# Two-layer gated cross-attention block on 8 cores: the head up to the first SwiGLU product, written in another order

## The chip, the cores and the metric

One Trainium2 chip; all 8 cores run the same program, each on its own 256 of the 2048 rows of x (4 sequences of 512, two cores to a sequence). The metric is the device time of the slowest core in microseconds; smaller is better.

## The reference, cut to what matters

```python
x = x + jnp.tanh(g_xattn[0]) * _L0_xattn_ref(_layernorm(x), ctx_1024, Wq, bq, Wk, bk)      # head
x = x + jnp.tanh(g_ffn[0])   * _L0_ffn_ref(_layernorm(x), w_gate_up, w_down)               # SwiGLU
x = x + jnp.tanh(g_xattn[1]) * _L1_xattn_ref(_layernorm(x), ctx_1024, Wq, Wk, Wv, Wo, gq, gk)
x = x + jnp.tanh(g_ffn[1])   * _L1_ffn_ref(_layernorm(x), gate_w, w1, b1, w2, b2, ...)     # experts
# _L0_xattn_ref: the context attends to itself, the result mixes the columns of the normed x
query, key = ctx @ Wq.T + bq, ctx @ Wk.T + bk
x_m = einsum('bln,bmn->blm', teacher_logits, softmax(query @ key.T))
# _L0_ffn_ref
gate, up = split(h @ w_gate_up.T); out = (silu(gate) * up) @ w_down.T
# _L1_xattn_ref: k and v come from the context alone (k is normed per head by its mean square)
```

All is fp32. The keys (K) and values (V) of the second attention depend on the context alone, so their products can stand anywhere ahead of it.

## The kernel before

Every product is done in three: each operand is split into a high half of a short fp32 form (`fp32r`) and a low half, the rest; high by high, high by low and low by high are added up in PSUM (`three`, lines 131 to 135). So each weight tile of 128x1024 that SyncE loads into one of 3 slots of `RAW` has a high half made by ScalarE (`tile_hi`, line 274) and a low half made by VectorE or GpSimd (`tile_lo`, line 279; the table `LO_ON_VECTOR` says which), both kept in a ring of 4. What comes out of PSUM and is multiplied again is split in the same way: ScalarE copies the high half, VectorE subtracts it.

The order of every engine's work is written out by hand; the engines meet at semaphores. There is no loop over rows outside: the 256 rows of a core are T = 2 tiles of 128, the 512 context rows are SC = 4.

The head, the part up to the first SwiGLU product, does this: TensorE warms up with products of the identity (`keep_warm`), then forms transposed queries and keys of the context (line 1027; ScalarE line 557 and VectorE line 765 split them), then four 128x512 tiles of scores (12 products on `QKh`, `QKl`), whose softmax is line 772 (maximum, VectorE), line 562 (exponential with row sums, ScalarE), lines 775 and 777 (reciprocal and scaling, VectorE). TensorE transposes the probabilities (line 1045; split at lines 570 and 784). Beside this the core's rows of x are normed: `ln_stats` on VectorE, `ln_rsqrt` on GpSimd, `ln_scale` on VectorE (line 312), transposes on TensorE (line 318), split at lines 329 and 334. The mix (24 products on `XTh`, `XTl`, `APTh`, `APTl`) and `residual` (line 793) end the first attention, and a second layer norm of the same kind gives the SwiGLU's input.

Between these steps TensorE does tasks of the second attention: `("V", q, t)` and `("K", q, t)` are quad q (4 heads) of the values or keys for context tile t, 6 products of 128x512 each (`kv_tensor`; ScalarE `kv_scalar`, VectorE `kv_vector`). `HEAD_FILL` puts V of quad 0, then K of quad 0, then V of quad 1 into the head. Keys are also squared (`k_square`, line 376), summed (line 387) and scaled on GpSimd (`k_scale`, lines 402, 404 and 407). In the SwiGLU, `SWIGLU_FILL` puts such tasks between the blocks g (gate, 24 products of 128x256), u (up, 24) and d (down, 12 of 128x512) of its 8 groups. In the head TensorE has 12 products for queries and keys, 12 for scores, 24 each for V0, the mix, K0 and V1: 120 of 128x512, and 32 transposes.

The lines that matter for the steps: `HEAD_FILL` and `KV_BANK` set order and PSUM bank of the tasks, `TILES` the order in which weight tiles are loaded, `EVAC_ORDER` what ScalarE, VectorE and GpSimd do for each block of the SwiGLU, where `("split", tile)` stands for the high and low half of the tile that takes this tile's place in the ring.

## Time and profile before

| | us |
|---|---|
| two timed runs | 334.63 and 357.44 (median 346.04) |
| profiled execution, slowest core | 334.69 |
| its span (core 4; all cores 331.3 to 333.0) | 333.0 |
| around the span (334.69 less 333.0) | 1.69 |
| first SwiGLU product on core 4, from the span's start | 45.99 |
| TensorE busy (share of the span) | 316.0 (95%) |
| VectorE, ScalarE, GpSimd busy | 232.9, 215.6, 153.1 |

The times of the table are of one profiled execution, taken on the slowest core, but for the first row. "Busy" for TensorE is from the start of a product to its modelled end, so products that follow each other overlap in it, and 95% is not 95% of its peak; the start-to-start distance of two products says what one costs.

### The profile page before, as it was taken

To read this page: it belongs to the slowest core of one execution; us is meant where nothing else is said; L and a number is where in the kernel's file an instruction comes from. 1 tells how busy PE (TensorE), PEld (TensorE's weight loads), DVE (VectorE), ACT (ScalarE), POOL (GpSimd) and SP (SyncE) were. 2 spreads that over 40 slices of the span, in tenths; PEclk is the share of its full clock that TensorE was granted. 3 is DMA by queue.
4 is the path that set the end of the run, shared out by engine and by line. 5 is a ranking of instruction groups with operands and counts; after the bars stand their busy time and mean duration, and the time that the engine had idled before them with its cause. 6 is when DMAs were issued, how large, how long until landed. Compare 5 with 4: busy or idle time off the path is not lost.

```text
span 333.0 us, 5464 instructions; the slowest of 8 cores (331.3 to 333.0 us)
## 1 busy us (share of the span) xinstructions
PE 316.0 (95%) x2001; PEld 281.2 (84%) x2001; DVE 232.9 (70%) x406; ACT 215.6 (65%) x369; POOL 153.1 (46%) x129
## 2 busy tenths in 40 slices
PE   7499989999999999989799999999999979999996
PEld 6388779989889889877689999998888869999895
DVE  2688567745744645786788887898998555966754
ACT  2375574875775775657766786787767537866641
POOL 2125574279179479384341544634413442444320
PEclk9789999999999999999999999999999999999999
DMA  5611413645446436332310303213100414565601
GB/s 179 232 63 18 174 65 126 192 127 189 132 122 189 135 121 203 122 125 66 126 54 12 90 38 127 65 66 125 40 26 0 138 55 132 184 196 193 212 35 63
DMA packets 11296, 37.92 MB, mean 114 GB/s; under 512 B 1515, under 2 KB 1771, under 8 KB 11270
## 3 DMA queue, kind: packets, MB, share of 16 engines
q1 hardware_dynamic: 11270, 37.58, 35.5%
q8 instruction: 16, 0.26, 0.3%
q14 instruction: 10, 0.08, 0.1%
HBM read 37.05 MB, written 0.52 MB: 113 GB/s over the span
## 4 chain that ended last, share of the span: by engine, by line
PE 71%; DVE 9%; POOL 8%; ACT 6%; issue 2%; DMA 2%; SPq 1%; ACTq 0%
PE PS L133 21%; PE PS L134 21%; PE PS L135 21%; PE PS L1136 4%; POOL WORK L407 3%; POOL RK L404 3%; DMA RAW<-wkv 2%; DVE XN L887 2%; PE PS L348 2%; ACT W_hi L274 1%; POOL W_lo L279 1%; POOL SSK L402 1%; DVE XN L312 1%; ACT PS L642 1%; DVE ST L299 1%
## 5 line engine op out<-in xcount | busy, mean ns | idle before, releaser
L279 POOL TENSOR_TENSOR W_lo<-RAW,W_hi 128x1024 fp32r<-128x1024 f32 x38 | 92.9, 2449 | 77.4 <-ACT W_hi L274 77.3
L274 ACT ACTIVATE W_hi<-RAW 128x1024 fp32r<-128x1024 f32 x68 | 71.4, 1054 | 15.3 <-PE PS L135 7.2
L133 PE MATMUL PS<-XTh,W_hi 128*128 128x256 f32 x208 | 59.2, 284 | 0.0
L135 PE MATMUL PS<-XTh,W_lo 128*128 128x256 f32 x208 | 58.8, 283 | 0.0
L134 PE MATMUL PS<-XTl,W_hi 128*128 128x256 f32 x208 | 58.8, 283 | 0.0
L279 DVE TENSOR_TENSOR W_lo<-RAW,W_hi 128x1024 fp32r<-128x1024 f32 x30 | 43.0, 1435 | 17.4 <-ACT W_hi L274 17.0
L134 PEld LDWEIGHTS PS<-XTl,W_hi 128*128 128x128 f32 x208 | 39.8, 192 | 0.6
L133 PEld LDWEIGHTS PS<-XTh,W_hi 128*128 128x128 f32 x208 | 39.8, 191 | 0.6
L135 PEld LDWEIGHTS PS<-XTh,W_lo 128*128 128x128 f32 x208 | 39.8, 192 | 0.0
L133 PE MATMUL PS<-W_hi,CTX_OR_PROBS 128*128 128x512 f32 x64 | 26.4, 412 | 5.9 <-DVE W_lo L279 4.2
L642 ACT ACTIVATE PS<-PS,NB,RQ 128x512 f32<-128x512 f32 x32 | 23.9, 747 | 10.2 <-DVE NB L876 10.2
L133 PE MATMUL PS<-W_hi,KT 128*128 128x512 f32 (+1 forms) x74 | 28.9, 390 | 0.0
L134 PE MATMUL PS<-W_lo,KT 128*128 128x512 f32 (+1 forms) x74 | 28.6, 387 | 0.0
L135 PE MATMUL PS<-W_hi,KT 128*128 128x512 f32 (+1 forms) x74 | 28.4, 384 | 0.0
L134 PE MATMUL PS<-W_lo,CTX_OR_PROBS 128*128 128x512 f32 x64 | 25.5, 399 | 0.0
L135 PE MATMUL PS<-W_hi,CTX_OR_PROBS 128*128 128x512 f32 x64 | 25.5, 399 | 0.0
L887 DVE TENSOR_SCALAR XN<-PS,RSUM 128x512 f32<-128x512 f32 x32 | 24.0, 751 | 1.1
L892 DVE TENSOR_TENSOR CTX_OR_PROBS<-PS,CTX_OR_PROBS 128x512 fp32r<-128x512 f32 x32 | 21.9, 685 | 4.2 <-ACT CTX_OR_PROBS L679 4.2
L870 DVE TENSOR_REDUCE NMAX<-PS 128x1 f32<-128x512 f32 x32 | 21.8, 681 | 0.0
L387 DVE TENSOR_REDUCE SSK<-SQ 128x4 f32<-128x512 f32 x16 | 11.0, 686 | 14.1 <-ACT SQ L376 14.1
L1136 PE MATMUL PS<-IDENT,XN 128*128 128x128 f32 x128 | 18.1, 276 | 2.5 <-DVE XN L887 2.5
L500 POOL TENSOR_SCALAR VQ<-VQ 128x4 f32<-128x4 f32 x8 | 1.8, 227 | 40.2 <-DVE VQ L860 40.2
(165 smaller groups left out, 792.4 us busy)
## 6 DMA issues: line engine op xcount, KB each, us to landing
RAW<-wb SPq DMA_DIRECT2D x24, 512.0 KB, 4.3
RAW<-wd SPq DMA_DIRECT2D x20, 512.0 KB, 4.1
RAW<-wc SPq DMA_DIRECT2D x16, 512.0 KB, 4.0
RAW<-wkv SPq DMA_DIRECT2D x8, 512.0 KB, 4.5
RAW<-ctx_t SPq DMA_DIRECT2D x2, 256.0 KB, 3.6
X<-x SPq DMA_DIRECT2D x1, 512.0 KB, 7.0
RAW<-wa SPq DMA_DIRECT2D x1, 256.0 KB, 3.3
out<-X SPq DMA_DIRECT2D x1, 256.0 KB, 2.2
```

The costliest lines, as they stand in the source:

```text
L133: nc.tensor.matmul(out, a_hi, b_hi, start=first, stop=False)
L134: nc.tensor.matmul(out, a_hi, b_lo, start=False, stop=False)
L135: return nc.tensor.matmul(out, a_lo, b_hi, start=False, stop=last)
L274: nc.scalar.activation(W_hi[:, i % RING, :], RAW[:, slot, :], ACT.Copy).then_inc(w_hi, 1)
L279: ops.tensor_tensor(W_lo[:, i % RING, :], RAW[:, raw_of(i)[0], :], f32(W_hi[:, i % RING, :]), ALU.subtract).then_inc(w_lo[LO_ON_VECTOR[i]], 1)
L387: nc.vector.tensor_reduce(SSK[:, t, :], SQ.rearrange("p (h d) -> p h d", h=4), AX_X, ALU.add).then_inc(k_sum, 1)
L404: nc.gpsimd.tensor_tensor(RK[:, t, :], SSK[:, t, :], NHALF[:, 0:4], ALU.pow).then_inc(k_rms, 1)
L642: nc.scalar.activation(PS[:, S_BANK + t, :], PS[:, S_BANK + t, :], ACT.Exp, bias=NB[:, t:t + 1], scale=RQ[:, h // 2 % 2, h % 2, t:t + 1], ...
L870: nc.vector.tensor_reduce(NMAX[:, t:t + 1], PS[:, S_BANK + t, :], AX_X, ALU.max, negate=True).then_inc(c_max, 1)
L887: nc.vector.tensor_scalar(P32[:, t, :], PS[:, S_BANK + t, :], RSUM[:, t:t + 1], None, ALU.mult).then_inc(c_nrm, 1)
L892: nc.vector.tensor_tensor(CP[:, 1, half], PS[:, T_BANK + j, :], f32(CP[:, 0, half]), ALU.subtract).then_inc(c_t_lo, 1)
L1136: last = nc.tensor.transpose(PS[:, T_BANK + j, c * N + t * P:c * N + (t + 1) * P], P32[:, t, (2 * j + c) * P:(2 * j + c + 1) * P], IDENT[: ...
```

## The change

The head is written in another order on all engines.

- TensorE: 9 warming products in place of 7. The 6 products of the queries come first, then the 6 of the keys, so the queries leave PSUM while the keys are made. The scores go in three rounds (high by high, low by high, high by low) over the four tiles. Then V of quad 0 (4 tasks), the transposed probabilities, V of quad 1 tasks 0 and 1 (their products with high halves of the weights first), the layer norm's transposes, the mix (in rounds as the scores; in PSUM banks 4 and 5), V of quad 1 tasks 2 and 3, and K of quad 0 tasks 0 and 1 with a transposed row tile ahead of each. K of quad 0 tasks 2 and 3 now stand in the SwiGLU, between g and u of group 0.
- Tasks use PSUM banks 0 to 3 in the head, where they used 2 and 3 (and 0 once).
- x is loaded in two halves, behind the first and the second weight tile; the small `COLS` (biases, gates) stands ahead of the first weight tile. The weight tiles come as V0, V1, K0.
- ScalarE does the first layer norm's scaling (x times 1/sigma, plus a shift that GpSimd works out: `ln_scale_first`, `ln_minus_mean`), and takes exponentials, copies of V and this scaling in turn.
- VectorE takes softmax steps, low halves of V and layer norm steps in turn.
- Low halves: V0 and g of group 0 go from VectorE to GpSimd, V1 and u of group 1 from GpSimd to VectorE. GpSimd waits for the second layer norm's scaling before u of group 0.
- In the SwiGLU the splits of the tiles that follow K0, g0 and u0 come in one row ahead of u0.

```diff
-WARM_UP, KEEP_WARM = 7, (6, 5)
+WARM_UP, KEEP_WARM = 9, (6, 5)
...
+    ("g", 0): [("K", 0, 2), ("K", 0, 3)],
...
+for _block in (("g", 0), ("u", 0)):
+    EVAC_ORDER.remove(("split", _block))
...
+HEAD_FILL = [("V", 0, t) for t in range(4)] + [("V", 1, t) for t in range(4)] + [("K", 0, 0), ("K", 0, 1)]
+HEAD_BANKS = [0, 1, 2, 3, 0, 1, 2, 3, 0, 1]
...
-TILES = [("V", 0), ("K", 0), ("V", 1)] + SWIGLU_TILES + [("V", 2), ("Wq", 0), ("V", 3)] + ATTENTION_TILES + EXPERT_TILES
+TILES = [("V", 0), ("V", 1), ("K", 0)] + [x for x in SWIGLU_TILES if x != ("K", 0)] + [("V", 2), ("Wq", 0), ("V", 3)] + ATTENTION_TILES + EXPERT_TILES
...
-LO_ON_VECTOR = [tile[0] in ("g", "d", "w2") or tile in (("V", 0), ("K", 1), ("K", 2), ("V", 2)) for tile in TILES]
+LO_ON_VECTOR = [tile[0] in ("g", "d", "w2") and tile != ("g", 0) or tile in (("V", 1), ("K", 1), ("K", 2), ("V", 2), ("u", 1)) for tile in TILES]
...
-        LN_BANKS = [[0, 1], [4, 5], [4, 5], [4, 5]]
+        MIX_BANK = 4
+        LN_BANKS = [[2, 3], [6, 7], [4, 5], [4, 5]]
...
+        def ln_minus_mean(pool, t):
+
+            pool.wait_ge(ln_rstd, t + 1)
+            nc.gpsimd.tensor_scalar(SHIFT[:, t:t + 1], MV[:, t, 0:1], RSTD[:, t:t + 1], -1.0, ALU.mult,
+                                    ALU.mult).then_inc(ln_shift, 1)
+
+        def ln_scale_first(act, t):
+
+            act.wait_ge(ln_shift, t + 1)
+            nc.scalar.activation(XN[:, t, :], X[:, t, :], ACT.Identity, bias=SHIFT[:, t:t + 1],
+                                 scale=RSTD[:, t:t + 1]).then_inc(ln_xn, 1)
...
-                sp.dma_start(X[:, :, :], x_in.rearrange("(t p) d -> p t d", p=P)).then_inc(x_ld, 16)
                 sp.dma_start(COLS[:, :], cols_in).then_inc(cols_ld, 16)
                 for i, tile in enumerate(TILES):
                     if i == 1:
+                        sp.dma_start(X[:, 0, :], x_in[0:P, :]).then_inc(x_ld[0], 16)
                         sp.wait_ge(ctx_lo, CC)
                     if i == 2:
+                        sp.dma_start(X[:, 1, :], x_in[P:2 * P, :]).then_inc(x_ld[1], 16)
...
-                ln_rsqrt(pool, 0)
-                for i in range(RING):
-                    if not LO_ON_VECTOR[i]:
-                        tile_lo(pool, nc.gpsimd, i)
+                tile_lo(pool, nc.gpsimd, 0)
+                ln_rsqrt(pool, 0, 0)
+                ln_minus_mean(pool, 0)
+                ln_rsqrt(pool, 0, 1)
+                ln_minus_mean(pool, 1)
+                tile_lo(pool, nc.gpsimd, 2)
+                tile_lo(pool, nc.gpsimd, 3)
+                ln_rsqrt(pool, 1, 0)
+                ln_rsqrt(pool, 1, 1)
+                pool.wait_ge(ln_xn, T * 2)
                 tile_after(("V", 0))
-                ln_rsqrt(pool, 1)
-                tile_after(("K", 0))
-                for t in range(SC):
-                    k_scale(pool, 0, t)
+                k_scale(pool, 0, 0)
+                k_scale(pool, 0, 1)
                 tile_after(("V", 1))
...
+                attention_exp(0)
+                attention_exp(1)
+                ln_scale_first(act, 0)
+                attention_exp(2)
+                kv_scalar(act, ("V", 0, 0))
+                attention_exp(3)
+                kv_scalar(act, ("V", 0, 1))
+                tile_hi(act, 1)
+                attention_hi(0)
+                kv_scalar(act, ("V", 0, 2))
+                attention_hi(1)
+                kv_scalar(act, ("V", 0, 3))
+                ln_scale_first(act, 1)
+                attention_hi(2)
+                attention_hi(3)
...
+                    attention_max(t)
+                    if t == 0:
+                        dve.wait_ge(x_ld[0], 16)
+                        ln_stats(dve, 0, 0)
+                for t in range(3):
+                    attention_norm(t)
+                kv_vector(dve, ("V", 0, 0))
+                attention_norm(3)
+                kv_vector(dve, ("V", 0, 1))
+                dve.wait_ge(x_ld[1], 16)
+                ln_stats(dve, 0, 1)
+                tile_lo(dve, nc.vector, 1)
+                kv_vector(dve, ("V", 0, 2))
+                kv_vector(dve, ("V", 0, 3))
+                for c in range(SC):
+                    attention_lo(c)
...
+                residual(0, a_o_mm, 1, 0, a_acc, MIX_BANK)
+                dve.wait_ge(a_acc, 1)
+                ln_stats(dve, 1, 0)
+                kv_vector(dve, ("V", 1, 0))
+                kv_vector(dve, ("V", 1, 1))
+                residual(1, a_o_mm, 2, 0, a_acc, MIX_BANK)
+                dve.wait_ge(a_acc, 2)
+                ln_stats(dve, 1, 1)
+                ln_scale(dve, 1, 0)
+                kv_vector(dve, ("V", 1, 2))
+                ln_scale(dve, 1, 1)
+                kv_vector(dve, ("V", 1, 3))
+                ln_lo_part(dve, 1, 0)
+                ln_lo_part(dve, 1, 1)
+                kv_vector(dve, ("K", 0, 0))
+                kv_vector(dve, ("K", 0, 1))
                 lo_after(dve, nc.vector, ("V", 0))
-
-                def residual(t, done, value, gate, acc):
-
-                    dve.wait_ge(done, value)
-                    nc.vector.scalar_tensor_tensor(X[:, t, :], PS[:, t, :], TG[:, gate:gate + 1], X[:, t, :], ALU.mult,
-                                                   ALU.add).then_inc(acc, 1)
-
-                dve.wait_ge(tanh_done, 1)
-                for t in range(T):
-                    residual(t, a_o_mm, t + 1, 0, a_acc)
-                    dve.wait_ge(a_acc, t + 1)
-                    ln_stats(dve, 1, t)
-                for t in range(T):
-                    ln_scale(dve, 1, t)
-                for task in HEAD_FILL[3][:2]:
-                    kv_vector(dve, task)
-                for t in range(T):
-                    ln_lo_part(dve, 1, t)
-                for task in HEAD_FILL[4][:2]:
-                    kv_vector(dve, task)
-                lo_after(dve, nc.vector, ("K", 0))
-                for task in HEAD_FILL[3][2:] + HEAD_FILL[4][2:]:
-                    kv_vector(dve, task)
                 lo_after(dve, nc.vector, ("V", 1))
...
+                for j in range(2):
+                    for sem_, value, w, rows, c in ((ctx_hi, 1, WAh, CTh, 0), (wa_lo, 1, WAl, CTh, 0), (ctx_hi, 2, WAh, CTh, 1),
+                                                    (wa_lo, 1, WAl, CTh, 1), (ctx_lo, 1, WAh, CTl, 0), (ctx_lo, 2, WAh, CTl, 1)):
                         pe.wait_ge(sem_, value)
-                        if c == 0:
+                        if sem_ is ctx_hi:
                             pe.wait_ge(wa_hi, 1)
-                        for j in range(2):
-                            last = nc.tensor.matmul(PS[:, A_QK_BANK[j], :], w[:, c, j * P:(j + 1) * P], rows[:, c, :],
-                                                    start=c == 0 and sem_ is ctx_hi, stop=c == CC - 1 and sem_ is ctx_lo)
-                            if c == CC - 1 and sem_ is ctx_lo:
-                                last.then_inc(a_qk_mm, 1)
-                kv_tensor(pe, HEAD_FILL[0][0])
-                pe.wait_ge(a_qk_lo, 2)
+                        last = nc.tensor.matmul(PS[:, A_QK_BANK[j], :], w[:, c, j * P:(j + 1) * P], rows[:, c, :],
+                                                start=c == 0 and sem_ is ctx_hi, stop=c == CC - 1 and sem_ is ctx_lo)
+                    last.then_inc(a_qk_mm, 1)
+                for q, k in ((QKh, QKh), (QKl, QKh), (QKh, QKl)):
+                    if q is k:
+                        pe.wait_ge(a_qk_hi, 2)
+                    else:
+                        pe.wait_ge(a_qk_lo, 1 if q is QKl else 2)
+                    for t in range(SC):
+                        last = nc.tensor.matmul(PS[:, 4 + t, :], q[:, 0, t * P:(t + 1) * P], k[:, 1, :], start=q is k, stop=k is QKl)
+                        if k is QKl:
+                            last.then_inc(a_e_mm, 1)
                 for t in range(SC):
-                    rows = slice(t * P, (t + 1) * P)
-                    three(nc, PS[:, 4 + t, :], QKh[:, 0, rows], QKl[:, 0, rows], QKh[:, 1, :], QKl[:, 1, :], True,
-                          True).then_inc(a_e_mm, 1)
-                pe.wait_ge(kv_free[0], 1)
-                for t in range(T):
-                    ln_transpose(pe, 0, t)
-                for task in HEAD_FILL[1]:
-                    kv_tensor(pe, task)
-                pe.wait_ge(a_nrm, SC)
+                    kv_tensor(pe, ("V", 0, t))
...
+                for t in range(2):
+                    pe.wait_ge(kv_free[t], 1)
+                    kv_products(pe, ("V", 1, t), (0, 1))
+                for t in range(2):
+                    kv_products(pe, ("V", 1, t), (2,)).then_inc(kv_mm, 1)
...
+                    for x, a in ((XTh, APTh), (XTh, APTl), (XTl, APTh)):
+                        if x is XTl:
+                            pe.wait_ge(ln_lo, t + 1)
+                        for c in range(DC):
+                            if t == 0 and a is APTh and x is XTh:
+                                pe.wait_ge(a_t_hi, c + 1)
+                            if t == 0 and c == 0 and a is APTh and x is XTh:
+                                pe.wait_ge(a_t_lo, 1)
+                            if t == 1 and c == 0 and a is APTh and x is XTh:
+                                pe.wait_ge(a_t_lo, 2)
+                            if t == 0 and a is APTl:
+                                pe.wait_ge(a_t_lo, c + 1)
+                            last = nc.tensor.matmul(PS[:, MIX_BANK + t, :], x[:, c, rows], a[:, c, :],
+                                                    start=c == 0 and x is XTh and a is APTh, stop=c == DC - 1 and x is XTl)
                     last.then_inc(a_o_mm, 1)
-                for task in HEAD_FILL[3]:
-                    kv_tensor(pe, task)
-                for t in range(T):
-                    ln_transpose(pe, 1, t)
-                for task in HEAD_FILL[4]:
-                    kv_tensor(pe, task)
+                kv_tensor(pe, ("V", 1, 2))
+                kv_tensor(pe, ("V", 1, 3))
+                for bank in range(T):
+                    pe.wait_ge(a_t_lo, SC)
+                    ln_transpose(pe, 1, bank)
+                    kv_tensor(pe, ("K", 0, bank))```

The order of instructions, as written, at three places. ScalarE, from the queries' split on; before: `KT<-PS,COLS` is the split of queries and keys, `WORK,SUMS<-PS,NMAX` the exponentials, `V<-PS` a value's high half, `KT<-PS` the transposed probabilities, `XTh<-PS` the layer norm's.

```order
L274 ACTIVATE W_hi<-RAW 128x1024
L557 ACTIVATE KT<-PS,COLS 128x512 x2
L368 ACTIVATE V<-PS 128x512
L274 ACTIVATE W_hi<-RAW 128x1024
L562 ACTIVATE WORK,SUMS<-PS,NMAX 128x512 x4
L329 ACTIVATE XTh<-PS 128x4x128 x2
L368 ACTIVATE V<-PS 128x512 x2
L570 ACTIVATE KT<-PS 128x512 x4
```

ScalarE, the same place, now:

```order
L596 ACTIVATE KT<-PS,COLS 128x512 x2
L281 ACTIVATE W_hi<-RAW 128x1024
L601 ACTIVATE WORK,SUMS<-PS,NMAX 128x512 x2
L326 ACTIVATE XN<-X,SHIFT,RSTD 128x512
L601 ACTIVATE WORK,SUMS<-PS,NMAX 128x512
L401 ACTIVATE V<-PS 128x512
L601 ACTIVATE WORK,SUMS<-PS,NMAX 128x512
L401 ACTIVATE V<-PS 128x512
L281 ACTIVATE W_hi<-RAW 128x1024
L606 ACTIVATE KT<-PS 128x512
L401 ACTIVATE V<-PS 128x512
L606 ACTIVATE KT<-PS 128x512
```

The weight tile's high half has moved from ahead of the queries to behind them, the layer norm's scaling (`XN<-X,SHIFT,RSTD`) is new on this engine, and the exponentials are no longer in one row. TensorE, from the scores (`PS<-KT`) to the mix (`PS<-KT,XTh`), now (`PS<-W_hi,CTX_OR_PROBS` are products of values and keys, `PS<-IDENT,WORK` and `PS<-IDENT,XN` transposes):

```order
L1095 MATMUL PS<-KT 128x512 x12
L368 MATMUL PS<-W_hi,CTX_OR_PROBS 128x512 x4
L368 MATMUL PS<-W_lo,CTX_OR_PROBS 128x512 x2
L368 MATMUL PS<-W_hi,CTX_OR_PROBS 128x512 x4
L368 MATMUL PS<-W_lo,CTX_OR_PROBS 128x512 x2
L368 MATMUL PS<-W_hi,CTX_OR_PROBS 128x512 x4
L368 MATMUL PS<-W_lo,CTX_OR_PROBS 128x512 x2
L368 MATMUL PS<-W_hi,CTX_OR_PROBS 128x512 x4
L368 MATMUL PS<-W_lo,CTX_OR_PROBS 128x512 x2
L1104 MATMUL PS<-IDENT,WORK 128x128 x16
L368 MATMUL PS<-W_hi,CTX_OR_PROBS 128x512 x8
L368 MATMUL PS<-W_lo,CTX_OR_PROBS 128x512 x4
```

Before, 6 products of one value task stood ahead of the scores and 12 between them and the transposed probabilities; now none stand ahead and 24 between, with 12 of the next quad behind the transposes. VectorE, where the SwiGLU begins, now (`SSK<-SQ` are the keys' sums, `PS<-WORK,PS` is silu(gate) times up of group 0):

```order
L353 TENSOR_TENSOR XTl<-PS,XTh 128x4x128 x2
L420 TENSOR_REDUCE SSK<-SQ 128x4 x2
L286 TENSOR_TENSOR W_lo<-RAW,W_hi 128x1024
L420 TENSOR_REDUCE SSK<-SQ 128x4 x2
L286 TENSOR_TENSOR W_lo<-RAW,W_hi 128x1024 x3
L890 TENSOR_TENSOR PS<-WORK,PS 128x512
```

The three low halves (u of group 1, d of group 0, g of group 2) now stand ahead of group 0's product of silu and up; before, one stood there and the others came behind.

## Rows read from the trace of the kernel before

**Rows 1.** The page, part 2: granted TensorE clock in 40 slices of 8.3 us.
```profile
PEclk9789999999999999999999999999999999999999
```

**Rows 2.** The cores: span and mean granted clock.
```profile
core 4: 333.0 us, clock 0.990
...
core 6: 331.3 us, clock 0.995
```

**Rows 3.** Timeline, TensorE: first SwiGLU product on core 6; first g0, u0 on core 4.
```profile
44.28 0.28 PE L133 MATMUL PS<-XTh,W_hi 128*128 128x256 f32 x1
...
45.99 0.28 PE L133 MATMUL PS<-XTh,W_hi 128*128 128x256 f32 x1
...
48.84 0.28 PE L133 MATMUL PS<-XTh,W_hi 128*128 128x256 f32 x1
```

**Rows 4.** Windows: stretch, length, busy of five engines, then clock, DMA share, GB/s.
```profile
12.00:13.00 1.00, 0.16 (x1) 0.16 (x1) 1.00 (x3) 0.68 (x2) 0.00 (x0) 0.54 0.45 184
...
18.00:19.00 1.00, 1.00 (x4) 0.75 (x4) 0.63 (x1) 0.59 (x2) 1.00 (x1) 0.55 0.00 0
...
40.00:50.00 10.00, 8.27 (x52) 7.05 (x51) 6.96 (x10) 8.09 (x14) 7.75 (x10) 1.00 0.16 54
```

**Rows 5.** Timeline of TensorE in the head: start, length, what; in brackets idle before, releaser.
```profile
5.62 3.02 PE L1027 MATMUL PS<-CTX_OR_PROBS,KT 128*128 128x512 f32 x12 [0.59 <-ACT CTX_OR_PROBS L551]
12.84 0.80 PE L133 MATMUL PS<-W_hi,CTX_OR_PROBS 128*128 128x512 f32 x1 [4.21 <-DVE W_lo L279]
...
13.86 0.63 PE L135 MATMUL PS<-W_hi,CTX_OR_PROBS 128*128 128x512 f32 x1
14.29 0.63 PE L133 MATMUL PS<-W_hi,CTX_OR_PROBS 128*128 128x512 f32 x1
...
23.53 1.91 PE L1045 MATMUL PS<-IDENT,WORK 128*128 128x128 f32 x16
25.20 0.48 PE L133 MATMUL PS<-W_hi,CTX_OR_PROBS 128*128 128x512 f32 x1
...
25.98 0.39 PE L133 MATMUL PS<-W_hi,CTX_OR_PROBS 128*128 128x512 f32 x1
...
26.66 0.39 PE L133 MATMUL PS<-KT,XTh 128*128 128x512 f32 x1
...
43.05 0.50 PE L133 MATMUL PS<-W_hi,CTX_OR_PROBS 128*128 128x512 f32 x1 [1.73 <-DVE V L396]
```

**Rows 6.** Timeline, 9 to 11 us: first uses of x, `COLS`, V0; 1/sigma on GpSimd.
```profile
9.18 0.69 DVE L299 BATCH_NORM_STATS2 ST<-X 128x6 f32<-128x512 f32 x1 [2.29 <-DMA X<-x]
9.36 0.21 ACT L553 ACTIVATE TG<-COLS 128x4 f32<-128x4 f32 x1 [3.27 <-DMA COLS<-cols]
...
10.48 1.06 ACT L274 ACTIVATE W_hi<-RAW 128x1024 fp32r<-128x1024 f32 x1 [0.91 <-DMA RAW<-wkv]
10.48 0.57 POOL L308 TENSOR_TENSOR RSTD<-VE,NHALF 128x1 f32<-128x1 f32 x1
```

**Rows 7.** Timeline of ScalarE and VectorE in the head, 11 to 27 us.
```profile
11.44 1.25 ACT L557 ACTIVATE KT<-PS,COLS 128x512 fp32r<-128x512 f32 x2
...
19.38 1.39 DVE L772 TENSOR_REDUCE NMAX<-PS 128x1 f32<-128x512 f32 x2 [0.32 <-PE PS L135]
...
20.10 0.69 ACT L562 ACTIVATE WORK<-PS,NMAX 128x512 f32<-128x512 f32 x1 [0.23 <-DVE NMAX L772]
...
22.65 0.49 DVE L777 TENSOR_SCALAR WORK<-WORK,RSUM 128x512 f32<-128x512 f32 x1
...
24.23 2.06 ACT L570 ACTIVATE KT<-PS 128x512 fp32r<-128x512 f32 x4
24.25 1.27 DVE L396 TENSOR_TENSOR V<-PS,V 128x512 fp32r<-128x512 f32 x2
```

**Rows 8.** Timeline of GpSimd and VectorE at two-operand work on SBUF.
```profile
51.20 2.40 POOL L279 TENSOR_TENSOR W_lo<-RAW,W_hi 128x1024 fp32r<-128x1024 f32 x1
51.23 3.45 DVE L279 TENSOR_TENSOR W_lo<-RAW,W_hi 128x1024 fp32r<-128x1024 f32 x1 [2.01 <-ACT W_hi L274]
```

135 lines of the change are left out of this document (65 added, 70 removed).

## The prediction

> **What bounds the kernel now.** I read the granted clock by slices first, then the cores, then the timeline of TensorE up to the first SwiGLU product, and last that of the engines that TensorE waits for. The clock is full in all slices but the first three [rows 1], so whatever the clock costs, it costs in the head. For the rest one comparison between cores does most of the work: core 4 starts its first SwiGLU product at 45.99 and ends at 333.0, core 6 starts at 44.28 and ends at 331.3 [rows 2, 3]. Both need 287.0 from that start to the end. So what follows runs at its own pace, and a start that is earlier by 1 us ends the core earlier by 1 us. The sum is therefore made on one number, the start of the first SwiGLU product, plus what is moved behind it. It is made against the profiled execution's 334.69 (333.0 of span and 1.69 around it). Of the two timed runs one, 334.63, stands beside that; the other, 357.44, and with it the median of 346.04, does not, and the sum says nothing about it.
>
> Where do the 45.99 go? TensorE starts the queries and keys at 5.62 [rows 5]. A product of 128x512 costs 0.227 from start to start at full clock (three in 25.98 to 26.66) and 0.43 at the lower one (13.86 to 14.29); 16 transposes cost 1.67 (23.53 to 25.20), 0.104 each [rows 5]. The head's 120 products then cost 27.2 and its 32 transposes 3.3. Between queries and the first value TensorE is idle for 4.21, because tile V0 arrives at 10.48, behind x at 9.18 and `COLS` at 9.36, and its halves take until 12.84; and in this idle time the granted clock falls to half, 1.2 GHz [rows 4, 5, 6]. It is back at 2.4 GHz late in the slice from 18 to 19 [rows 4]. The 14 products in between (6.1 us at 0.43) lose 14 x 0.20 = 2.8. Another 1.73 is idle at 43.05, waiting for a PSUM bank [rows 5]. 5.62 + 27.2 + 3.3 + 2.8 + 4.21 + 1.73 = 44.9; the 1.1 left are short waits.
>
> **The change part by part.**
>
> *Moved work.* Two tasks of K0 leave the head and stand behind the first g: 12 products, 12 x 0.227 = 2.73. This is no gain, it is owed later.
>
> *Queries first, `COLS` earlier.* The keys' last product starts at about 8.3 (12 starts of 0.227 from 5.62, and 0.2 of waiting for the context's low half) and has landed 0.4 later, 8.74. The queries' copy is done by then; that of the keys takes 0.63 [rows 7], so the scores start at 9.45, with TensorE idle for 0.9 where it was idle for 4.21. The copies need `COLS`. It now stands behind the context alone, which is there before 5.62; I take it as landed by 7.4, at no cost. If it landed at 9.36 as before, the scores would start 2.2 later.
>
> *Scores to probabilities.* 12 products from 9.45; by rounds, the first tile is complete at 11.8, the last at 12.5. V0's four tasks follow at once, 24 x 0.227, to 17.7. V0's low half is on GpSimd now, 2.40 [rows 8] in place of VectorE's 1.2: high half at 9.45 if the tile is there, low half at 12.9, needed at 13.2. If V0 lands at 10.48 as before, the low half ends at 14.0 and holds TensorE for 0.8; but the softmax ends later than V0's tasks anyway, so that costs some 0.3. VectorE: four maxima of 0.69 [rows 7] and the statistics of the first row tile (0.69 [rows 6], and an estimate of 0.14 for their aggregate) end at 15.4; four scalings of 0.60 (0.49 and an estimate of 0.11 for the reciprocal ahead) and one low half of V, 0.64 [rows 7], end at 18.5. ScalarE's exponentials of 0.69 [rows 7], with one layer norm scaling and one copy between them, end at 17.6, ahead of their use. So TensorE waits 0.8 for the last scaling. The half of x that the statistics need is issued behind V0; before, all of x and V0 were there by 10.48, and it is needed at 12.5, so I give it no cost; every microsecond beyond 12.5 would be one lost.
>
> *Transposes, V1, layer norm.* 13 transposes (three are done ahead) and 12 products of V1, then 8 transposes, bring TensorE to 23.4. There it needs the layer norm's high half. ScalarE has, from 17.4 on, a weight tile (1.0), four copies of probabilities (0.52 each), three of V, and the second row tile's scaling, which waits for GpSimd. GpSimd is late for a reason that the trace shows: VectorE's low half that began at 51.23 took 3.45, because GpSimd's of 51.20 held it until 53.60 [rows 8]. Two-operand work of these two engines on SBUF goes one after the other, and V1's low half on VectorE (20.0 to 21.2) stands in front of GpSimd's 1/sigma of 0.57 [rows 6]. The scaling ends at 22.8, two copies and the high half at 24.3: TensorE waits 1.0.
>
> *Mix to g0.* 24 products to 30.0, V1's other two tasks to 32.7, K0's two tasks with 8 transposes to 36.4; VectorE's residuals, statistics and scalings fit beside them. GpSimd has the low halves of K0 and g0 by 30.8 and 1/sigma by 31.7, needed at 32.0. The last low half needs K0's copy on ScalarE ahead of it and comes at 36.6: another 0.2.
>
> *The sum of the head.* 5.62 + 108 x 0.227 (24.5) + transposes not hidden (3.0) + idle 0.9 + 0.8 + 1.0 + 0.2 (2.9) + 0.5 for six changes between transposes and products (0.1 each, by the 0.32 from 25.20 to the next start) and the 0.1 of rounding = 36.6. No idle time here is above 1.0, and 1.73 at 43.05 left the clock at 1.00 [rows 4, 5], so I take it as full throughout. The first u then starts at 36.6 + 2.85 (24 starts, 45.99 to 48.84 [rows 3]) + 2.73 + 0.02 = 42.2 against 48.84: 6.6 earlier.
>
> *Slowest core.* The sum starts from core 4's 5.62. Without the wait for V0 the start of the queries decides, and another core may get its context later; half a microsecond at most by how far cores differ in rows 3 (1.7, much of it clock). I add 0.4.
>
> *Start of the SwiGLU.* VectorE now has three low halves in a row ahead of group 0's product, and GpSimd scales keys beside them, one after the other. I find the hidden low half at 51.1 and its need at 51.6 (u0, g1, u1 at 2.85 and 8 transposes): slack 0.5, no loss. GpSimd's new wait ahead of u0's low half has keys' scaling queued behind it; it ends at 33.9, the low half at 36.3, needed at 42.2. If the cover is gone, each hold costs up to 53.60 - 51.23 = 2.4, and I add 0.1 for it.
>
> 334.69 - 6.6 + 0.4 + 0.1 = 328.6. A rounder view of the same: 2.8 of clock and 3.8 of idle time go.
>
> The Trainium skill says in "SBUF — State Buffer", section "Who interferes with whom", that a VectorE instruction with two SBUF inputs contends with a GpSimd instruction that reads SBUF, and that whoever comes second is blocked fully. By this rule, too, moving u of group 1 to VectorE puts its low half behind GpSimd's key scaling. The 3.45 of rows 8 agree. The price without it would be 1.0 less in the head, and the sum 327.6.
>
> **The rivals.**
>
> *A, TensorE alone bounds the head.* ScalarE's copies and the port order are kinder than I count, and of the 2.9 idle only the keys' copy, 0.9, is left: start at 34.6, and 334.69 - 8.6 + 0.4 = 326.5. For it: work without idle time is 33.7 of my 36.6. Against it: three engines hand on to each other here in every step.
>
> *B, the gain is given back in part.* `COLS` or x lands late (up to 2.2), or tiles for u1, d0 and g2 come late behind GpSimd (up to 2.4). One of them gives 328.6 + 2.3 = 330.9. For it: x took until 9.18 as third transfer [rows 6], and now stands behind V0. Against it: needs are 2 us later than that.
>
> *C, slower than before.* The clock falls in the head and stays low, since TensorE now waits in several short places from 8.5 on. Place: scores to mix, 72 products. Price: 0.20 each, 14.4 in all, so 343. It decides from 31 products on: 6.1 / 0.20 = 30.5. For it: one wait of 4.21 was enough before, and the clock took until 18.9 to return [rows 4, 5]. Against it: 1.73 was not enough, and the longest wait I find is 1.0.
>
> *D, nothing moves.* The SwiGLU is paced by its tiles, not by its start, and waits there: 334.7. Against it: 287.0 on two cores that start 1.7 apart [rows 2, 3].
>
> **How the numbers follow.** The forecast has 0.59, A 0.20, B 0.13, C 0.04, D 0.04. 2% of 334.69 is 6.7 us, so the line is at 328.0; 2% is about what a measurement of this kernel can tell from no change. The forecast's own range, 327.2 to 329.8, lies across it: I count 0.19 of its 0.59 as faster by over 2%. Faster: 0.19 + 0.20 = 0.39. Within: 0.40 + B 0.13 + D 0.04 = 0.57. Slower: 0.04. The range from 326.2 (A and a little) to 331.5 (B and a little) leaves out C, D and the ends of A and B, together under 0.2.
>
> **What would show it.** In the profile after: clock 1.00 from 12 to 19; scores starting at about 9.5; waits of TensorE of about 0.8 ahead of the transposed probabilities and 1.0 ahead of the mix; first SwiGLU product at 36.6, the first u at 42.2, and from there the same distance to the end as before. Wrong: a granted clock below 1 after 6 us, a wait for `COLS` or x, a first SwiGLU product after 39, or TensorE idle between u of group 0 and d of group 0.

## The result

The changed kernel takes 331.28 us in the median of 11 runs (330.06 to 334.32), the kernel before 335.25 in 10 runs on the same chips. The ratio is 0.9893 [0.9865, 0.9921]: about 4 us faster, within 2%. The forecast was 328.6, so 2.7 us of the expected gain are missing. (Some executions of most of these kernels run several per cent longer, with a lower clock on some cores; they are left out of all ratios and counts, and two of the kernels below, `a_hold` and `a_pe_split`, have only one run each that counts, no ratio, and a trace of an execution that is left out.)

The profiled execution took 329.46. The clock, which was low for six microseconds in the head of the kernel before [rows 1], reads full everywhere, and the cores lie within 0.9 us. The page's clock by slices, then the cores:

```profile
PEclk9999999999999999999999999999999999999999
```
```profile
core 0: 326.8 us, clock 0.999
...
core 2: 327.7 us, clock 1.000
```

Core 2 is the slowest. Its timeline of TensorE, which answers to [rows 3, 5] (start, length, what; in brackets the idle time before it and what ended it):

```profile
5.58 0.73 PE L1086 MATMUL PS<-CTX_OR_PROBS,KT 128*128 128x512 f32 x2
7.67 2.60 PE L1086 MATMUL PS<-CTX_OR_PROBS,KT 128*128 128x512 f32 x10 [1.36 <-ACT CTX_OR_PROBS L591]
11.05 3.06 PE L1095 MATMUL PS<-KT 128*128 128x512 f32 x12 [0.78 <-ACT KT L596]
13.95 1.07 PE L368 MATMUL PS<-W_hi,CTX_OR_PROBS 128*128 128x512 f32 x4
...
19.40 2.02 PE L1104 MATMUL PS<-IDENT,WORK 128*128 128x128 f32 x16
...
25.70 2.12 PE L1129 MATMUL PS<-KT,XTh 128*128 128x512 f32 x8 [0.65 <-ACT XTh L348]
...
37.90 0.39 PE L138 MATMUL PS<-XTh,W_hi 128*128 128x256 f32 x1
...
43.63 0.28 PE L138 MATMUL PS<-XTh,W_hi 128*128 128x256 f32 x1
```

The idle time of 4.21 ahead of the first value [rows 5] is gone, and so is the 1.73. In their place stands a wait that was not there before: two products start at 5.58, and the third waits 1.36 for the second half of the context. It is read on ScalarE, whose copies of the context (L591) and of queries and keys (L596) and first use of `COLS` (L593) are these, on the same core:

```profile
6.99 0.63 ACT L591 ACTIVATE CTX_OR_PROBS<-RAW 128x512 fp32r<-128x512 f32 x1 [1.46 <-DMA RAW<-ctx_t]
7.52 0.19 ACT L593 ACTIVATE TG<-COLS 128x4 f32<-128x4 f32 x1
8.93 0.69 ACT L596 ACTIVATE KT<-PS,COLS 128x512 fp32r<-128x512 f32 x1 [1.22 <-PE PS L1086]
10.31 0.69 ACT L596 ACTIVATE KT<-PS,COLS 128x512 fp32r<-128x512 f32 x1 [0.69 <-PE PS L1086]
```

`COLS`, which was first used at 9.36 [rows 6], is now in use at 7.52 and holds nothing. What is late is the DMA of the context's second half, released at 6.99. The first SwiGLU product starts at 37.90; on the eight cores it is between 36.91 and 37.90, where it was between 44.28 and 45.99 [rows 3]. From it to the core's end it is 289.8 to 289.9 on all eight, which is the 287.0 of before and the 2.75 of the two moved K0 tasks. So the start, less the moved work, still is the whole story of this execution: 45.99 to 37.90, less 2.75, is 5.3, and 333.0 to 327.7 is 5.3.

The other runs, which have no trace, list each core's span. In all 11 of them half of the cores end by 327.0 to 327.7, as here, but the slowest at 328.3 to 332.6: mostly a single core, not always the same one, 1.0 to 5.3 us behind that half, in five runs at a mean clock of 0.999 or above, in six at 0.984 to 0.995. The profiled execution is the one in which no core fell behind.

### The profile page after: what moved, and what is told of

Its sections match the earlier page's. It is cut to its first block, busy times and chain, and to the rows that moved or that the text cites. A ratio compares the mean times of both kernels' runs of the same rounds, so it can differ in the third digit from the quotient of the medians.

```text
span 327.7 us, 5480 instructions; the slowest of 8 cores (326.8 to 327.7 us)
## 1 busy us (share of the span) xinstructions
PE 314.4 (96%) x2005; PEld 279.6 (85%) x2005; DVE 229.2 (70%) x404; ACT 216.7 (66%) x371; POOL 156.5 (48%) x131
## 4 chain that ended last, share of the span: by engine, by line
PE 69%; DVE 10%; POOL 9%; ACT 6%; issue 2%; DMA 2%; SPq 0%
PE PS L138 18%; PE PS L140 18%; PE PS L139 18%; PE PS L368 5%; PE PS L1210 4%; POOL WORK L440 3%; POOL RK L437 3%; DVE XN L947 2%; PE PS L385 2%; PE PS L1129 2%; DMA RAW<-ctx_t 2%; POOL W_lo L286 1%; DVE ST L307 1%; ACT W_hi L281 1%; POOL SSK L435 1%
## 5 line engine op out<-in xcount | busy, mean ns | idle before, releaser
L286 POOL TENSOR_TENSOR W_lo<-RAW,W_hi 128x1024 fp32r<-128x1024 f32 x38 | 93.0, 2451 | 73.8 <-ACT W_hi L281 73.1
L281 ACT ACTIVATE W_hi<-RAW 128x1024 fp32r<-128x1024 f32 x68 | 71.2, 1055 | 13.6 <-PE PS L140 6.1
L138 PE MATMUL PS<-XTh,W_hi 128*128 128x256 f32 x208 | 59.3, 285 | 0.1
L140 PE MATMUL PS<-XTh,W_lo 128*128 128x256 f32 x208 | 58.9, 283 | 0.0
L286 DVE TENSOR_TENSOR W_lo<-RAW,W_hi 128x1024 fp32r<-128x1024 f32 x30 | 40.2, 1344 | 14.8 <-ACT W_hi L281 14.5
L138 PEld LDWEIGHTS PS<-XTh,W_hi 128*128 128x128 f32 x208 | 39.8, 191 | 1.1 <-DVE XTl L353 0.5
L140 PEld LDWEIGHTS PS<-XTh,W_lo 128*128 128x128 f32 x208 | 39.8, 192 | 0.0
L368 PE MATMUL PS<-W_hi,CTX_OR_PROBS 128*128 128x512 f32 x128 | 34.9, 396 | 0.0
L138 PE MATMUL PS<-W_hi,KT 128*128 128x512 f32 (+1 forms) x74 | 28.9, 390 | 0.0
L140 PE MATMUL PS<-W_hi,KT 128*128 128x512 f32 (+1 forms) x74 | 28.4, 384 | 0.0
L368 PEld LDWEIGHTS PS<-W_hi,CTX_OR_PROBS 128*128 128x128 f32 x128 | 23.0, 189 | 4.4 <-DVE KT L424 0.3
L420 DVE TENSOR_REDUCE SSK<-SQ 128x4 f32<-128x512 f32 x16 | 11.0, 686 | 12.7 <-ACT SQ L409 12.7
L440 POOL TENSOR_TENSOR WORK<-WORK,RK 128x512 f32<-128x512 f32 x16 | 19.2, 1198 | 1.3
```

Of the source, the lines that this page charges most:

```text
L138: nc.tensor.matmul(out, a_hi, b_hi, start=first, stop=False)
L140: return nc.tensor.matmul(out, a_lo, b_hi, start=False, stop=last)
L281: nc.scalar.activation(W_hi[:, i % RING, :], RAW[:, slot, :], ACT.Copy).then_inc(w_hi, 1)
L286: ops.tensor_tensor(W_lo[:, i % RING, :], RAW[:, raw_of(i)[0], :], f32(W_hi[:, i % RING, :]), ALU.subtract).then_inc(w_lo[LO_ON_VECTOR[i]], 1)
L368: last = nc.tensor.matmul(PS[:, KV_BANK[kv_at(task)], :], x[:, c, rows], w[:, c * 512:(c + 1) * 512], start=c == 0 and k == 0, stop=c == C ...
L440: nc.gpsimd.tensor_tensor(k, k, RK[:, t, :].unsqueeze(2).to_broadcast([P, 4, HD]), ALU.mult).then_inc(k_norm, 1)
```

## The experiments

Three theories of the missing 2.7 us. T1: the second half of the context now lies on the path; the core that gets it last sets the time. T2: the slowest core loses it by its clock, for a reason of its own. T3: it is lost behind the head, in the SwiGLU or later. All ratios are to the kernel before, measured beside it; 1% is 3.35 us.

**The context's second half made later, in the changed kernel** (`a_ctx_late`): it is issued behind tile V0.

```diff
-for c in range(CC):
-    sp.dma_start(RAW[:, 0, c * S:(c + 1) * S], ctx_in[:, c * S:(c + 1) * S]).then_inc(ctx_ld[c], 16)
+sp.dma_start(RAW[:, 0, 0 * S:(0 + 1) * S], ctx_in[:, 0 * S:(0 + 1) * S]).then_inc(ctx_ld[0], 16)
 ...
     if i == 1:
+        sp.dma_start(RAW[:, 0, 1 * S:(1 + 1) * S], ctx_in[:, 1 * S:(1 + 1) * S]).then_inc(ctx_ld[1], 16)
```

> The changed kernel, with the second half of the context loaded behind tile V0 in place of ahead of COLS. Theory 1 (the start of queries and keys now lies on the path, and the core whose context comes last sets the time): the second half comes about 2 us later on every core (512 KB more ahead of it), the first SwiGLU product and the span move by as much, ratio 0.995 in place of 0.989. Theory 2 (the clock is what the slowest core loses): TensorE idles 3 us or more ahead of the scores, the granted clock falls on most cores, ratio 0.998 or more, with a clock of 0.990 to 0.995. Theory 3 (the missing part is lost in the SwiGLU or behind it): ratio stays at 0.989.

Measured 1.0010 [0.9992, 1.0027]: the whole gain is gone. The second half was copied at 7.68 to 9.53 on the eight cores, and the scores started at 13.29 to 15.51. Core 0, timeline of TensorE:

```profile
5.62 1.22 PE L1086 MATMUL PS<-CTX_OR_PROBS,KT 128*128 128x512 f32 x2
10.10 4.63 PE L1086 MATMUL PS<-CTX_OR_PROBS,KT 128*128 128x512 f32 x10 [3.26 <-ACT CTX_OR_PROBS L591]
15.51 2.81 PE L1095 MATMUL PS<-KT 128*128 128x512 f32 x11 [0.78 <-ACT KT L596]
```

Here a second cost is to be seen. The ten products behind the wait take 4.63 in place of the 2.60 above, 0.43 from start to start, the pace of the lower clock [rows 5]. So the scores come 6.1 after the second half on this core, where it was 4.06 on core 2 of the changed kernel: 2.0 dearer by the pace. All eight cores of this run have ten products at 4.09 to 4.64, behind waits of 2.09 to 3.73. On cores 2, 3, 5 and 7 the two products ahead of the wait took 0.71 to 0.87, and the granted clock falls to 0.50 towards the end of the wait or just behind it. On the other four, core 0 among them, these two were slow already (1.20 to 1.22), so there the pace did not fall with the wait but stayed low behind it.

**The same delay in the kernel before** (`b_ctx_late`): the second half is issued behind x.

```diff
-for c in range(CC):
-    sp.dma_start(RAW[:, 0, c * S:(c + 1) * S], ctx_in[:, c * S:(c + 1) * S]).then_inc(ctx_ld[c], 16)
+sp.dma_start(RAW[:, 0, 0 * S:(0 + 1) * S], ctx_in[:, 0 * S:(0 + 1) * S]).then_inc(ctx_ld[0], 16)
 sp.dma_start(X[:, :, :], x_in.rearrange("(t p) d -> p t d", p=P)).then_inc(x_ld, 16)
+sp.dma_start(RAW[:, 0, 1 * S:(1 + 1) * S], ctx_in[:, 1 * S:(1 + 1) * S]).then_inc(ctx_ld[1], 16)
 sp.dma_start(COLS[:, :], cols_in).then_inc(cols_ld, 16)
```

> The kernel before, with the second half of the context loaded behind x. Theory 1: nothing moves, ratio 1.000 within 0.003, since tile V0 at 10.5 us decides there and hides a context that comes 2 us later. Theories 2 and 3 say nothing of this kernel; if it were slower by 2 us, the context would have been on the path of the old kernel too and theory 1 would fall.

Measured 0.9988 [0.9977, 0.9998], with the second half at 8.23 to 9.50. In the old order it costs nothing: there TensorE waited until 12.84 for V0 anyway [rows 5]. These two runs together show T1's mechanism: the same delay is free before and costs 4 us after.

**The second half issued on another queue** (`a_ctx_act`): ScalarE starts it, so that SyncE's issues don't stand ahead of it.

```diff
-for c in range(CC):
-    sp.dma_start(RAW[:, 0, c * S:(c + 1) * S], ctx_in[:, c * S:(c + 1) * S]).then_inc(ctx_ld[c], 16)
+sp.dma_start(RAW[:, 0, 0 * S:(0 + 1) * S], ctx_in[:, 0 * S:(0 + 1) * S]).then_inc(ctx_ld[0], 16)
 ...
+act.dma_start(RAW[:, 0, 1 * S:(1 + 1) * S], ctx_in[:, 1 * S:(1 + 1) * S]).then_inc(ctx_ld[1], 16)
 for c in range(CC):
     act.wait_ge(ctx_ld[c], 16)
```

> The changed kernel, with the second half of the context issued by ScalarE's queue at the start, beside SyncE's transfers. Theory 1: it comes up to 0.9 us earlier (SyncE issues one transfer each 0.45 us), ratio 0.986 to 0.988; if the rate of the transfers and not their issue decides when it comes, 0.989 as the changed kernel. Theories 2 and 3: 0.989.

Measured 0.9894 [0.9875, 0.9913], as the changed kernel. The halves now come together, and the first half is later: 5.38 to 7.06. So it is not the issue on SyncE that makes the second half late. That the two transfers share one rate fits the rows; why some cores get theirs later than others stays open. On core 2 even the first product waits, and the twelve run mostly at the lower pace (0.38 from start to start):

```profile
7.75 4.62 PE L1086 MATMUL PS<-CTX_OR_PROBS,KT 128*128 128x512 f32 x12 [2.38 <-ACT CTX_OR_PROBS L591]
13.14 3.00 PE L1095 MATMUL PS<-KT 128*128 128x512 f32 x12 [0.78 <-ACT KT L596]
```

**The weights held back until the context is there** (`a_hold`).

```diff
 sp.dma_start(COLS[:, :], cols_in).then_inc(cols_ld, 16)
+for c in range(CC):
+    sp.wait_ge(ctx_ld[c], 16)
 for i, tile in enumerate(TILES):
```

> The changed kernel, with SyncE waiting for both halves of the context ahead of V0 and all that follows. If the kernel's own later transfers hold up the context (a form of theory 1), the context comes 0.5 to 1 us earlier on the late cores and the spread of the cores shrinks; V0 comes later by 1 to 2 us, which costs up to 0.8: ratio 0.986 to 0.990. If they do not, only V0's lateness shows: ratio 0.990 to 0.993. Theories 2 and 3: 0.989 to 0.992.

This gave no ratio. The one run that counts took 329.13. In the trace the second half's copy starts at 6.25 to 6.38 where it has a row of its own, and the scores start at 9.5 to 10.7. That fits T1, and decides nothing about the time.

**The products in the old order** (`a_pe_order`): the change orders the twelve products by query, then key, so that the third needs the context's second half. Here the six on the first half stand first, as before, and only the seventh needs the second.

```diff
-for j in range(2):
-    for sem_, value, w, rows, c in ((ctx_hi, 1, WAh, CTh, 0), (wa_lo, 1, WAl, CTh, 0), (ctx_hi, 2, WAh, CTh, 1),
-                                    (wa_lo, 1, WAl, CTh, 1), (ctx_lo, 1, WAh, CTl, 0), (ctx_lo, 2, WAh, CTl, 1)):
+for sem_, value, w, rows, c in ((ctx_hi, 1, WAh, CTh, 0), (wa_lo, 1, WAl, CTh, 0), (ctx_lo, 1, WAh, CTl, 0),
+                                (ctx_hi, 2, WAh, CTh, 1), (wa_lo, 1, WAl, CTh, 1), (ctx_lo, 2, WAh, CTl, 1)):
+    ...
+    for j in range(2):
```

> The changed kernel, with the 12 products of queries and keys in the old order: the six of the context's first half for both, then the six of its second half. Theory 1 (the second half of the context decides on the slowest core): from its landing to the scores 6 products stand in place of 10, so the scores start about 0.9 us earlier after it, 3.1 in place of 4.06, and the time falls by 0.9: ratio 0.986 to 0.987 in place of 0.989. If the context is not on the path of the slowest core (theories 2 and 3): 0.989 or a little more, since the queries now leave PSUM later.

Measured 0.9839 [0.9817, 0.9862], 329.50 in the median: better than the changed kernel by 0.5%, with intervals that don't meet. From the second half's copy to the scores it is 3.46 on the two cores on which TensorE waits between the halves (4.06 in the changed kernel; 3.1 was expected, but the wait for the keys' copy is now 1.13 in place of 0.78). The time fell by 1.8 us, more than these 0.6; what the pace behind the wait has to do with it is seen in the next run.

**One step further** (`a_pe_split2`): as `a_pe_order`, but of the six second-half products the queries' stand ahead of the keys', so that the queries' copy is done while TensorE works on the keys. It was run twice: `a_pe_split` had one run that counts, of 329.4, and no ratio.

```diff
+first = [(ctx_hi, 1, WAh, CTh, 0), (wa_lo, 1, WAl, CTh, 0), (ctx_lo, 1, WAh, CTl, 0)]
+second = [(ctx_hi, 2, WAh, CTh, 1), (wa_lo, 1, WAl, CTh, 1), (ctx_lo, 2, WAh, CTl, 1)]
+for j, (sem_, value, w, rows, c) in [(j, x) for x in first for j in range(2)] + \
+        [(0, second[0]), (1, second[0])] + [(j, x) for j in range(2) for x in second[1:]]:
```

> The changed kernel with the products on the context's first half done for queries and keys first, then those on the second half, the queries' ahead of the keys'. Theory T1 (the context's second half is on the path): after its arrival some 3.5 us to the scores in place of 4.06, and the queries' copy is done while TensorE works on the keys: 329.2 to 329.6, ratio 0.983 to 0.985. Theory T3 (the rest is lost in the SwiGLU or behind it): 331.3, as the changed kernel.

> Once more the changed kernel with the products on the context's first half done first and the queries' second-half products ahead of the keys' (the first try gave no ratio). Theory T1 (the context's second half is on the path): after its arrival some 3.5 us to the scores in place of 4.06: 329.2 to 329.6, ratio 0.983 to 0.985. Theory T3 (the rest is lost in the SwiGLU or behind it): 331.3, as the changed kernel.

Measured 0.9832 [0.9816, 0.9847], 329.38 (329.10 to 329.47). It can't be told from `a_pe_order`, and both beat the kernel before and the changed one. From the second half's copy to the scores it is 3.26 on the two cores that wait. Core 6, whose second half came latest (copied at 7.77), TensorE:

```profile
5.41 1.64 PE L1087 MATMUL PS<-CTX_OR_PROBS,KT 128*128 128x512 f32 x6
8.46 1.69 PE L1087 MATMUL PS<-CTX_OR_PROBS,KT 128*128 128x512 f32 x6 [1.41 <-ACT CTX_OR_PROBS L591]
11.03 3.02 PE L1097 MATMUL PS<-KT 128*128 128x512 f32 x12 [0.89 <-ACT KT L596]
```

The wait is as long as on core 2 of the changed kernel, but the half came 0.8 later, and the scores start at the same time. And the products behind the wait keep their full pace. In the changed kernel's order such an arrival is much dearer: core 3 of `a_ctx_late`, with its second half at 7.68, waited 2.09, took 4.15 for its ten products, and started its scores at 13.29, where core 6 here, with 7.77, starts them at 11.03. In its four timed runs the slowest core ends at 327.4 to 327.7, where the changed kernel's ended at 328.3 to 332.6. T3 falls with this: nothing behind the head was touched, and 2 us came back.

**The loads in the old order** (`a_old_loads`, the changed kernel with x ahead of `COLS` and V0) **and the new order alone** (`b_loads`, the kernel before with x behind `COLS` and V0). The first:

```diff
+sp.dma_start(X[:, 0, :], x_in[0:P, :]).then_inc(x_ld[0], 16)
+sp.dma_start(X[:, 1, :], x_in[P:2 * P, :]).then_inc(x_ld[1], 16)
 sp.dma_start(COLS[:, :], cols_in).then_inc(cols_ld, 16)
 for i, tile in enumerate(TILES):
     if i == 1:
-        sp.dma_start(X[:, 0, :], x_in[0:P, :]).then_inc(x_ld[0], 16)
         sp.wait_ge(ctx_lo, CC)
     if i == 2:
-        sp.dma_start(X[:, 1, :], x_in[P:2 * P, :]).then_inc(x_ld[1], 16)
```

The second:

```diff
-sp.dma_start(X[:, :, :], x_in.rearrange("(t p) d -> p t d", p=P)).then_inc(x_ld, 16)
 sp.dma_start(COLS[:, :], cols_in).then_inc(cols_ld, 16)
 for i, tile in enumerate(TILES):
     if i == 1:
+        sp.dma_start(X[:, :, :], x_in.rearrange("(t p) d -> p t d", p=P)).then_inc(x_ld, 16)
```

> The changed kernel, with x loaded ahead of COLS and V0 as before. By the prediction's price, COLS at 9.36 puts the copies 2.2 us later on a core whose context is there at 5.6: ratio 0.995. By theory 1 the slowest core has its second half of the context at 8 to 8.5 us and reaches its copies at 10.4 to 11 anyway, so that COLS at 9.4 to 10.5 costs little there: ratio 0.989 to 0.992, with the first SwiGLU product 1 to 2 us later on the fast cores and the same on the slow ones.

> The kernel before, with the load order of the change alone: COLS ahead of V0, x whole behind it. V0 lands at about 9.3 in place of 10.5, TensorE idles some 3 us in place of 4.21. If the load order is most of the gain, the clock no longer falls on most cores and the ratio is 0.988 to 0.991, as of the whole change; if the rebuilt order is the gain, 0.995 to 1.000 (1.2 us from V0 at most, and x, now last, may give it back).

Measured 0.9927 [0.9903, 0.9951] and 1.0027 [1.0014, 1.0041]. Within the rebuilt head the new load order may be worth 1 us, but its interval and that of the changed kernel overlap. By itself it gives nothing, and even costs 0.9 us: V0 comes at 9.0 to 10.2, and the clock falls as before on seven cores. It could not gain, since in the old order VectorE takes the statistics of x ahead of V0's low half, and x now comes last, at 10.25 to 11.47. So the first value starts at 13.1 to 14.3, where it was 12.6 to 13.9. Core 0 of `b_loads`, VectorE:

```profile
10.28 0.69 DVE L299 BATCH_NORM_STATS2 ST<-X 128x6 f32<-128x512 f32 x1 [1.56 <-DMA X<-x]
...
11.90 1.19 DVE L279 TENSOR_TENSOR W_lo<-RAW,W_hi 128x1024 fp32r<-128x1024 f32 x1
```

In `a_old_loads`, core 5 is a late core. Its second half came at 8.29; TensorE, and three windows (length, busy of five engines, then clock, DMA share, GB/s):

```profile
5.54 0.94 PE L1086 MATMUL PS<-CTX_OR_PROBS,KT 128*128 128x512 f32 x2
8.98 4.15 PE L1086 MATMUL PS<-CTX_OR_PROBS,KT 128*128 128x512 f32 x10 [2.49 <-ACT CTX_OR_PROBS L591]
13.91 3.03 PE L1095 MATMUL PS<-KT 128*128 128x512 f32 x12 [0.78 <-ACT KT L596]
```
```profile
9.00:10.00 1.00, 1.00 (x3) 0.76 (x4) 0.86 (x2) 0.21 (x1) 0.00 (x0) 0.73 0.53 206
10.00:14.00 4.00, 3.22 (x9) 2.10 (x7) 0.86 (x2) 1.52 (x3) 0.00 (x0) 0.64 0.81 273
14.00:18.00 4.00, 4.00 (x18) 3.29 (x19) 2.31 (x5) 1.58 (x3) 2.53 (x2) 1.00 0.00 1
```

It ends at 330.6 with a mean clock of 0.994, while the other seven end at 326.9 to 327.9. So on this core T2 is not a rival but a part of T1: here the clock fell just behind the wait of 2.49, and it held after 1.20 and 1.28 on cores 1 and 2 of the same run; the loss by the clock is seen where the context was late.

**The low half of u of group 1 back on GpSimd** (`a_u1_pool`).

```diff
-LO_ON_VECTOR = [tile[0] in ("g", "d", "w2") and tile != ("g", 0) or tile in (("V", 1), ("K", 1), ("K", 2), ("V", 2), ("u", 1)) for tile in TILES]
+LO_ON_VECTOR = [tile[0] in ("g", "d", "w2") and tile != ("g", 0) or tile in (("V", 1), ("K", 1), ("K", 2), ("V", 2)) for tile in TILES]
```

> The changed kernel, with the low half of u of group 1 back on GpSimd. The prediction saw slack of 0.5 us here with it on VectorE and no loss: by it nothing moves, ratio 0.989 within 0.002. If the SwiGLU's start holds part of the missing gain (theory 3), the distance from the first SwiGLU product to the end, 289.8 us on all cores of the changed kernel, moves with it.

Measured 1.0033 [1.0017, 1.0049]: this one entry carries some 4.7 us, more than the whole difference between the two kernels. The head is as in the changed kernel (first SwiGLU product at 36.8 to 37.7 on seven cores), but from there to the end it takes 294.8 to 296.0 in place of 289.8. Core 4, TensorE, GpSimd and two windows:

```profile
52.04 0.58 PE L138 MATMUL PS<-XTh,W_hi 128*128 128x256 f32 x1 [3.19 <-POOL W_lo L286]
...
52.64 0.41 PE L140 MATMUL PS<-XTh,W_lo 128*128 128x256 f32 x1
52.85 0.41 PE L138 MATMUL PS<-XTh,W_hi 128*128 128x256 f32 x1
```
```profile
46.60 1.94 POOL L437 TENSOR_TENSOR RK<-SSK,NHALF 128x4 f32<-128x4 f32 x1
48.62 1.06 POOL L440 TENSOR_TENSOR WORK<-WORK,RK 128x512 f32<-128x512 f32 x1
49.64 2.35 POOL L286 TENSOR_TENSOR W_lo<-RAW,W_hi 128x1024 fp32r<-128x1024 f32 x1
```
```profile
50.00:52.00 2.00, 0.00 (x0) 0.00 (x0) 0.69 (x1) 0.51 (x2) 1.99 (x1) 0.83 0.00 0
52.00:58.00 6.00, 5.96 (x28) 5.96 (x29) 0.36 (x1) 1.01 (x1) 0.00 (x0) 0.50 0.72 188
```

GpSimd scales keys until 49.6 and only then makes the tile; TensorE waits 3.19, and then the clock stands at its lower level for 6 us, products of u of group 1 0.21 apart in place of 0.12. In the changed kernel, core 2, VectorE makes this tile while GpSimd scales (the bracket is again idle time and what ended it):

```profile
46.16 4.20 DVE L286 TENSOR_TENSOR W_lo<-RAW,W_hi 128x1024 fp32r<-128x1024 f32 x3 [0.26 <-ACT W_hi L281]
46.97 1.20 POOL L435 TENSOR_SCALAR SSK<-SSK 128x4 f32<-128x4 f32 x1
48.26 1.86 POOL L437 TENSOR_TENSOR RK<-SSK,NHALF 128x4 f32<-128x4 f32 x1
50.20 1.06 POOL L440 TENSOR_TENSOR WORK<-WORK,RK 128x512 f32<-128x512 f32 x1
51.63 0.69 DVE L877 TENSOR_TENSOR HIDDEN_OR_QUERIES<-PS,HIDDEN_OR_QUERIES 128x512 fp32r<-128x512 f32 x1 [0.67 <-ACT HIDDEN_OR_QUERIES L647]
53.05 0.48 PE L138 MATMUL PS<-W_hi,HIDDEN_OR_QUERIES 128*128 128x512 f32 x1
```

The hidden low half ends at 52.3, and the first product of d of group 0 starts at 53.05 with no wait: 0.7 to spare.

The eighth core of this run, core 7, answers another question. Up to the scores nothing differs between this kernel and the changed one, and core 7 is a late core in that head. Its second half is copied at 7.44:

```profile
5.54 1.20 PE L1086 MATMUL PS<-CTX_OR_PROBS,KT 128*128 128x512 f32 x2
8.12 3.96 PE L1086 MATMUL PS<-CTX_OR_PROBS,KT 128*128 128x512 f32 x10 [1.38 <-ACT CTX_OR_PROBS L591]
12.86 3.01 PE L1095 MATMUL PS<-KT 128*128 128x512 f32 x12 [0.78 <-ACT KT L596]
```

Its scores come 1.8 later than on core 2 of the changed kernel. Of this, 0.45 is the later half and 1.36 the pace of the ten products (5.42 from the copy to the scores, in place of 4.06), although the granted clock reads 1.00 all through this stretch. Its first SwiGLU product starts at 39.65, 2.0 to 2.8 behind the other seven. With the 289.85 of the changed kernel from there to the end, and the 1.69 around the span, that would be 331.2, where the median of the changed kernel is 331.28.

**The clock alone, in the kernel before** (`b_warm`, `b_warm14`): 8, then 14 products of the identity between the queries and keys and the first value. Nobody reads their result. With 8 (`b_warm14` has 14 in this place):

```diff
+keep_warm(8, 0)
 kv_tensor(pe, HEAD_FILL[0][0])
```

> The kernel before, with 8 idle products of the identity (a result that nobody reads, about 0.48 us each, 3.8 us together) between the queries and keys and the first value, where TensorE stood idle for 4.21 us and the granted clock fell. If the head lost 2.8 us of clock there, as the sum of the prediction has it, the clock is 1.00 from 12 to 19 us, the first SwiGLU product starts some 2.8 us earlier, and the time is 335.3 - 2.8 = 332.5, ratio 0.992. If something other than TensorE sets the pace of that stretch (the value tiles, the softmax), the clock is full and the start moves by less than 1 us: ratio over 0.997.

> The kernel before, with 14 idle products of the identity behind the queries and keys (at full clock 0.244 us each, 3.4 us; with 8 of them 1.6 to 3.2 us of idle time were left and three cores still lost clock). Five cores of the run with 8 held the clock and took 32.8 us from V0's high half to the first SwiGLU product, the three others 34.1 to 34.3; before, two cores take 35.1 and 35.5 and six 34.1 to 34.4. If the fall of the clock costs the 2.8 us of the prediction on the core that decides, ratio 0.992. If on most cores it costs 1.3 to 1.5, ratio 0.995 to 0.997, all cores at clock 1.00 with 32.8 from V0's high half. If the clock costs nothing that the time shows, 1.000.

Measured 0.9986 [0.9958, 1.0013] and 0.9994 [0.9978, 1.0009]: nothing either time. With 8 the filling was too short (16 instructions in 1.95, 0.122 each, and not the 0.24 that I had read from the warm-up), and three cores still lost clock. With 14 all eight cores have a clock of 1.00, and from V0's high half to the first SwiGLU product seven take 32.8 to 32.9 (the eighth 33.6); in the profile of before it is 34.1 to 34.3 on six cores, 35.1 and 35.5 on two. So the fall of the clock did cost 1.3 to 2.7 in the head. But the time did not follow: cores 1, 2, 3 and 7 keep the old 287.0 from there to the end, while 0, 4, 5 and 6 lose 0.7 to 1.5 of it. Core 4, TensorE and ScalarE:

```profile
9.59 3.29 PE L1015 MATMUL PS<-IDENT 128*128 128x128 f32 x28
13.96 0.50 PE L133 MATMUL PS<-W_hi,CTX_OR_PROBS 128*128 128x512 f32 x1 [1.08 <-DVE W_lo L279]
...
82.15 0.76 PE L348 MATMUL PS<-IDENT,WORK 128*128 128x128 f32 x5 [1.18 <-POOL WORK L407]
```
```profile
65.65 1.06 ACT L274 ACTIVATE W_hi<-RAW 128x1024 fp32r<-128x1024 f32 x1 [1.22 <-DMA RAW<-wb]
```

At 82.15 the transposes of keys wait for GpSimd, which in the profile of before cost 0.2 there at most. A weight tile comes 1.22 late from DMA at 65.65, and VectorE and GpSimd are late behind it. That this tile is the cause is argued from these rows; that the old plan gives back an earlier start on some cores is shown.

## Why the prediction was off

*The chain from the first SwiGLU product to the end* was right: 287.0 and the moved 2.73 were forecast, 289.8 to 289.9 was measured on eight cores. So was the full clock in the profiled execution, `COLS` in time, and no wait for x.

*The step that failed* is the start of the scores: "The sum starts from core 4's 5.62 ... half a microsecond at most by how far cores differ ... I add 0.4", and before it, the context "is there before 5.62". Core 4 of the kernel before had both halves of the context together at 4.93. Six of the other seven copied the second half at 6.44 to 8.56; core 3, with the latest, still started its first value at 13.77, behind V0 like the rest. I read the arrival from one core, in a kernel in which it was hidden, and the cores' spread from a place behind that cover. I also missed that the new order of products moves the first need of the second half from the seventh product to the third. On core 2 of the profiled execution the scores come at 11.05 in place of 9.45. Of the 1.6, 0.4 was allowed for. On core 7 of `a_u1_pool`, in the same head, they come at 12.86, 3.4 late.

*What follows in the head* came out close: scores to first SwiGLU product 26.85 (forecast 27.15), and 26.80 to 26.85 on all cores. (The forecast's sum lost the 0.2 of waiting for the context's low half that its own step counts; by its parts this stretch is 27.4.) Its parts differ more than the sum. The wait for the keys' copy was 0.78 (0.9). That ahead of the transposed probabilities, forecast as 0.8, did not come; that ahead of the mix was 0.65 (1.0), and its mechanism is there on core 2, GpSimd behind VectorE and the copies behind GpSimd:

```profile
21.06 1.19 DVE L286 TENSOR_TENSOR W_lo<-RAW,W_hi 128x1024 fp32r<-128x1024 f32 x1
21.23 1.10 POOL L313 TENSOR_SCALAR VE<-MV 128x1 f32<-128x1 f32 x1 [4.93 <-DVE MV L309]
...
23.38 0.82 ACT L326 ACTIVATE XN<-X,SHIFT,RSTD 128x512 f32<-128x512 f32 x1 [1.02 <-POOL SHIFT L320]
...
25.05 1.08 ACT L348 ACTIVATE XTh<-PS 128x512 fp32r<-128x512 f32 x2
```

The last low half held TensorE as forecast (0.2): it ended at 37.84. The two products ahead start at 37.20 and, 0.23 later, at 37.43, so the first SwiGLU product was due at 37.66, and started at 37.90. PEld is its weight load:

```profile
37.90 0.19 PEld L138 LDWEIGHTS PS<-XTh,W_hi 128*128 128x128 f32 x1 [0.51 <-DVE XTl L353]
```

So for the profiled execution: 328.6 + 1.2 (scores) - 0.3 (scores to SwiGLU) - 0.1 (behind it) = 329.4, against 329.46.

*The rest, from 329.46 to 331.28,* I put down to the same failed step, in runs in which one core gets the context later than 7. Core 7 of `a_u1_pool` shows such a core in the changed kernel's own head (331.2 by the sum above), core 5 of `a_old_loads` another, and the orders that cover the wait bring the slowest core back to 327.4 to 327.8 in nine of their ten runs that count (329.2 in the tenth). Had I taken the latest core of the profile of before, 8.56, with the 4.06 and 26.85 of now, the sum would be 8.56 + 4.06 + 26.85 + 289.85 + 1.69 = 331.0. That this falls so near is in part luck: it has no loss of pace in it, and core 5 of `a_old_loads`, with 8.29, took 5.62 to its scores in place of 4.06. How much of the 1.8 us between the profiled execution and the median is a later half, and how much the pace behind the wait, stays open; the forecast had neither, as it took the clock as full throughout. That the slow cores in the timed runs of the changed kernel itself had a late context was not seen, since these runs have no trace. The five of them with a mean clock of 0.999 or above are no argument against it: in `a_ctx_act` cores 0, 1, 4 and 6 have a clock of 1.000, take 4.46 to 4.70 for the twelve products, and end at 329.2 to 329.5.

*The clock's 2.8 us* were core 4's alone (2.7 against `b_warm14`). Six cores lost 1.3 to 1.5 and core 2 lost 2.3, and core 4 stood last because it lost most clock, not because its context was late. So the sum took the best context and the worst clock from one core. And the clock is not a gain that can be had by itself (`b_warm14`).

*The start of the SwiGLU* was costed at 0.1 by a slack of 0.5; measured is no loss and a slack of 0.7. But the sum did not see what this edit is for here: without it 4.7 us go, through a wait of 3.19 and the clock behind it. I had priced what the edit costs, and not what the earlier start costs without it. So the premise that an earlier start ends a core as much earlier, read from two cores 1.7 apart, held here because of this edit: without it the way to the end grows to 294.8 to 296.0, and in `b_warm14` four cores give back 0.7 to 1.5. The hold is in the rows: GpSimd's 1.04 becomes 1.86 and its 0.23 becomes 1.20 beside VectorE's three low halves (46.97 and 48.26 above), which agrees with the rule of the Trainium skill ("SBUF — State Buffer", section "Who interferes with whom") that was cited ahead.

*The rivals.* A did not come: the context stands ahead of TensorE. B came out at the right size, 330.9, by luck, for a reason that it did not name: not `COLS`, x or the tiles, but the context. C's mechanism is real, in a small form: the clock falls in the head of a late core and returns within it, and does not hold until the mix. D fell: the start moved, and the end with it. Its mechanism, a SwiGLU that waits for its tiles, is what `a_u1_pool` shows when the edit is left out.

## What to carry to other kernels

Before a wait is removed, list everything that it hid, on every core: an arrival that was harmless behind a cover has its spread in the trace, and the latest core of that spread sets the new time. Put the work that needs the first half of an input ahead of all that needs the second: it cost 0.1 to 0.35 here, by a longer wait for the keys' copy, and on the late core of `a_pe_split2` it kept TensorE at work for longer and at full pace behind the wait. When the head gets shorter, ask of each tile behind it whether its maker is free that much earlier too.

## What was unexpected in the hardware

The products of core 0 in `a_ctx_late` run 0.43 apart, the pace of 1.2 GHz, while the row for that stretch reads a granted clock of 1.00; on core 5 of the same run the same pace goes with 0.50:

```profile
10.00:14.00 4.00, 3.90 (x9) 3.13 (x10) 1.57 (x3) 0.83 (x3) 0.00 (x0) 1.00 0.37 127
```
```profile
10.00:14.00 4.00, 4.00 (x9) 3.14 (x10) 1.55 (x3) 0.73 (x2) 0.00 (x0) 0.50 0.57 193
```

On such cores the first two products, at 5.54 or later, are already slow (1.20 to 1.22 for the pair, in place of 0.73), although nine warm-up products stood ahead of them. Of the cores with such a pair, those that went on after a wait of 0.74 or less were at full pace in the ten products that followed (core 1 of the changed kernel: 2.61); core 7 of `a_u1_pool`, with a wait of 1.38, was not (3.96). The length of the wait alone does not tell: core 1 of `b_ctx_late` came out of 2.55 at full pace (1.66 for six products), core 3 of `a_ctx_late` out of 2.09 at the lower (4.15 for ten). Where the granted clock reads 1.00 early in a program, the distance between two starts is the better witness. Why the record has no fall there stays open.
